# Routing tables of two expert blocks ahead of the expert loop, and shared second products placed later

**Trace summary.** How to read it: one execution, slowest core, us unless ns; L and a number is a source line. 1 busy time by engine, 2 the same in 40 slices (tenths; PEclk the granted TensorE clock), 3 DMA queues, 4 the chain that set the end, 5 groups by cost and what they waited for, 6 DMA issues and landing times.

```text
span 678.1 us, 9755 instructions
## 1 busy us (share of the span) xinstructions
PE 528.8 (78%) x3178; PEld 443.4 (65%) x3182; DVE 439.9 (65%) x928; ACT 366.1 (54%) x893; POOL 235.5 (35%) x234
## 2 busy tenths in 40 slices
PE   4935953357436989999999999787999988998836
PEld 3724842123224989999999887675888766776734
DVE  5949997999997254564444513634888766685516
ACT  1646645345445556766677247322777656676610
POOL 2021001034233211101111231143678787778720
PEclk9985978577855989999999999996999999999979
DMA  8960000028000000000000002000688765776557
GB/s 278 382 228 0 1 0 0 0 71 252 0 1 1 24 23 2 24 25 24 26 0 2 0 1 67 25 1 22 201 240 245 207 186 164 219 218 190 156 199 270
DMA packets 44053, 67.43 MB, mean 99 GB/s; under 512 B 11149, under 2 KB 27142, under 8 KB 43876
## 3 DMA queue, kind: packets, MB, share of 16 engines
q1 hardware_dynamic: 36836, 64.62, 30.0%
q0 software_dynamic: 7168, 2.20, 1.6%
HBM read 66.81 MB, written 17.72 MB: 125 GB/s over the span
## 4 chain that ended last, share of the span: by engine, by line
PE 38%; DVE 27%; DMA 11%; issue 9%; POOL 8%; ACT 5%; SPq 1%; POOLq 0%; DVEq 0%; ACTq 0%
DMA region<-x_rows,region 5%; PE ps L721 5%; PE ps L932 5%; PE ps L890 4%; PE ps L723 4%; PE ps L722 4%; DVE region L1713 3%; POOL region L674 3%; POOL y_rows L683 3%; DMA y_rows<-region 2%; PE ps L1082 2%; DMA region<-y_rows 2%; PE ps L921 2%; PE ps L964 2%; PE ps L904 2%
## 5 line engine op out<-in xcount | busy, mean ns | idle before, releaser
L1713 DVE TENSOR_TENSOR region<-ps,region 32x136 f32<-32x136 f32 x128 | 38.1, 297 | 74.1 <-PE ps L890 72.6
L721 PE MATMUL ps<-nTh,high 128*128 128x272 f32 (+2 forms) x248 | 75.5, 305 | 9.8 <-ACT region L1288 8.7
L674 POOL DMA_INDIRECT region<-x_rows,region x64 | 71.3, 1114 | 34.0 <-issue 15.8
L683 POOL DMA_INDIRECT y_rows<-region x64 | 74.1, 1157 | 19.5 <-issue 12.2
L722 PE MATMUL ps<-nTl,high 128*128 128x272 f32 (+2 forms) x248 | 72.8, 293 | 0.0
L634 POOL COPY region<-region 32x544 f32<-32x544 f32 x32 | 26.1, 815 | 134.3 <-DVE region L1732 132.8
L1082 PE MATMUL ps<-region 88*128 88x256 f32 x256 | 66.5, 383 | 0.0
L1849 DVE TENSOR_TENSOR w_low<-region,high 128x704 fp32r<-128x704 f32 x64 | 56.9, 890 | 12.2 <-ACT high L1388 11.9
L723 PE MATMUL ps<-nTh,pairs_low 128*128 128x272 f32 x192 | 56.5, 294 | 0.0
L721 PEld LDWEIGHTS ps<-nTh,high 128*128 128x128 f32 (+2 forms) x248 | 47.2, 190 | 12.2 <-ACT region L1288 10.2
L1388 ACT ACTIVATE high<-region 128x704 fp32r<-128x704 f32 x64 | 50.4, 787 | 0.7 <-DMA region<-moe_w 0.5
(11 more groups left out here) (247 smaller groups left out, 1374.9 us busy)
## 6 DMA issues: line engine op xcount, KB each, us to landing
region<-moe_w SPq DMA_DIRECT2D x64, 352.0 KB, 3.6
region<-moe_w SPq DMA_DIRECT2D x64, 176.0 KB
y_rows<-zrow SPq DMA_DIRECT2D x1, 6528.0 KB, 24.8
region<-y_rows SPq DMA_DIRECT2D x8, 768.0 KB, 9.2
region<-wqkv SPq DMA_DIRECT2D x8, 384.0 KB, 3.1
region<-ffn_w SPq DMA_DIRECT2D x2, 1024.0 KB, 8.1
region<-patches SPq DMA_DIRECT2D x3, 384.0 KB, 8.3
region<-patches SPq DMA_DIRECT2D x1, 1152.0 KB, 10.7
```

The costliest lines, as they stand in the source:

```text
L674: nc.gpsimd.indirect_dma_start(out=xb[m8], out_offset=None, in_=x_rows, in_offset=bass.IndirectOffsetOnAxis(ap=sloti[:, m8:m8 + 1], axis=0 ...
L683: nc.gpsimd.indirect_dma_start(out=y_rows, out_offset=bass.IndirectOffsetOnAxis(ap=sld[m8], axis=0), in_=yb[m], in_offset=None, bounds_che ...
L721: nc.tensor.matmul(out, parts_a[0], parts_b[0], start=first, stop=False)
L1713: last = V.tensor_tensor(sc[r, s0:s0 + 8, 0:T].rearrange("p (a b) t -> p a b t", a=4), ps[r, 4:8, 0:4 * GW].rearrange("p a (b h t) -> p a ...
```

**Starting point.**

| what | us |
|---|---|
| median of 3 runs | 676.55 |
| lowest, highest | 675.38, 679.25 |
| the profiled execution, its own time | 680.2 |
| its span in the trace | 678.1 |
| TensorE matmuls busy | 528.8 (78%) |
| VectorE busy | 439.9 (65%) |
| ScalarE busy | 366.1 (54%) |
| GpSimd busy | 235.5 (35%) |

**Task.**

```python
def _L1_ffn_ref(x, gate_w, gate_b, w1, w2, w3, ws1, ws2, ws3):
    E = 64; K = 6; CAP = 128
    xf = x.reshape(-1, D)
    scores = softmax(xf @ gate_w.T, axis=-1)
    _, idx = jax.lax.top_k(scores + gate_b, K)
    weights = jnp.take_along_axis(scores, idx, axis=1)
    flat_e = idx.reshape(-1)
    order = jnp.argsort(flat_e)
    ...
    xb = jnp.zeros((E, CAP, D), xf.dtype).at[se, pos].set(xf[tok], mode='drop')
    h = silu(jnp.einsum('ecd,eid->eci', xb, w1)) * jnp.einsum('ecd,eid->eci', xb, w3)
    yb = jnp.einsum('eci,edi->ecd', h, w2)
    ...
    y = jnp.zeros_like(xf).at[tok].add(contrib * wf[:, None])
    z = silu(xf @ ws1.T) * (xf @ ws3.T) @ ws2.T
    return (y + z).reshape(shape)
```

**Patch.** The index table `sloti` holds two blocks instead of one. The tables of block 0 and of block 1 are both made ahead of the loop; inside the loop the table of block b+2 is made during block b, in one piece instead of two halves. The third and fourth second product move behind the rank matmuls, the last three move into the loop (step 3 of blocks 0, 1 and 2), and unit 9 moves ahead of the first place_slots. GpSimd issues three gathers, a multiply, two gathers and two multiplies ahead of the loop. ScalarE loads its tables for Exp after the last logit copy and for Silu right after Exp.

```diff
-        sloti = reg2.cut([P, EB]).bitcast(U32)
+        spare = reg2.cut([P, 1])
+        sloti = reg2.cut([P, 2 * EB]).bitcast(U32)
...
             def gather(e, b, m8):
                 m = m8 % 4
-                pool.wait_ge(s_tab, 2 * b + 1 + m8 // 4)
+                at = EB * (b % 2) + m8
+                pool.wait_ge(s_tab, b + 1)
...
-            gather(0, 0, 0)
-            gather(1, 0, 1)
-            for k in range(9, 3 * CH):
-                gated_shared(k)
-                gather(k - 7, 0, k - 7)
+            for e in range(3):
+                gather(e, 0, e)
+            gated_shared(9)
+            for e in range(3, 5):
+                gather(e, 0, e)
+            gated_shared(10)
+            gated_shared(11)
...
-            second_shared(0)
-            second_shared(1)
-            for k in range(3, 6):
+            second_shared(0, 2)
+            second_shared(1, 3)
+            for k in range(3, 7):
                 shared(k)
-            pe.wait_ge(s_glg, 1)
-            second_shared(2)
             pe.wait_ge(s_mc, 3)
             pe.wait_ge(s_sel, 1)
...
             mm.then_inc(s_before, 1)
-            second_shared(3)
-            shared(6)
+            pe.wait_ge(s_glg, 1)
+            second_shared(2, 4)
+            second_shared(3, 2)
             shared(7)
...
             shared(8)
-            second_shared(4)
+            shared(9)
             place_slots(0)
-            second_shared(5)
-            for k in range(9, 3 * CH):
-                shared(k)
-            for t in range(6, NT):
-                second_shared(t)
+            second_shared(4, 3)
+            pe.wait_ge(s_tab, 1)
+            for c in range(3):
+                spread_groups(5 + c, 1, c)
+            second_shared(5, 4)
+            shared(10)
+            place_slots(1)
+            shared(11)
+            pe.wait_ge(s_sh_ev, 6 * CH)
...
                 if n == 0:
-                    pe.wait_ge(s_h4, NT)
+                    pe.wait_ge(s_h4, 6)
...
-                if m8 in (4, 5, 6) and (n < E - 2 * EB):
-                    q, c = b + 2, m8 - 4
+                if m8 < 3 and 0 <= n < E - 2 * EB:
+                    q, c = b + 2, m8
...
-                if m8 == 1 and (0 <= n < E - EB):
-                    place_slots(b + 1)
+                if m8 == 3 and 0 <= b < 3:
+                    pe.wait_ge(s_val, 3 * b + 5)
+                    second_shared(6 + b, 6)
+                if m8 == 5 and 0 <= n < E - 2 * EB:
+                    if b < 3:
+                        pe.wait_ge(s_h4, 7 + b)
+                    place_slots(b + 2)
...
-                if q == 1:
-                    nc.scalar.activation(gsum[:, 0:1], mhalf[:, 0:1], ACT.Exp)
+            nc.scalar.activation(gsum[:, 0:1], mhalf[:, 0:1], ACT.Exp)
             act.wait_ge(s_glg, 1)
             nc.scalar.activation(lg, lg, ACT.Exp).then_inc(s_gexp, 1)
+            nc.scalar.activation(spare, mhalf[:, 0:1], ACT.Silu)
...
-            def keep_slots(q, half):
+            def keep_slots(q):
+                at, to = EB * q, EB * (q % 2)
+                dve.wait_ge(s_tabps, q + 1)
+                V.tensor_scalar(slotf[:, at:at + EB], ps[:, 6, 0:EB], -1.0, float(SKIP), ALU.mult, ALU.add).then_inc(s_slot, 1)
+                for e in range(at - EB - 2, at - EB):
+                    if e >= 0:
+                        dve.wait_ge(s_got[e % 4], 4 * (e - e % 4) + 16)
+                dve.wait_ge(s_slot, q + 1)
+                V.tensor_scalar(sloti[:, to:to + EB], slotf[:, at:at + EB], 0.0, None, ALU.add).then_inc(s_tab, 1)
...
-            shared_sum(3)
+            shared_sum(2, 4)
             dve.wait_ge(s_rep, 3)
             mask_groups(ps[:, 5:8, :].rearrange("p a b -> p (a b)")[:, 0:N], 0, N)
             best_slots(0)
             widen_slots(0)
-            shared_sum(4)
-            keep_slots(0, 0)
-            keep_slots(0, 1)
-            for t in range(5, NT):
-                shared_sum(t)
+            shared_sum(3, 2)
+            keep_slots(0)
+            shared_sum(4, 3)
+            dve.wait_ge(s_rep, 6)
+            mask_groups(ps[:, 5:8, :].rearrange("p a b -> p (a b)")[:, 0:N], 0, N)
+            best_slots(1)
+            widen_slots(1)
+            shared_sum(5, 4)
+            keep_slots(1)
...
-                if m8 in (2, 6) and (0 <= n < E - EB):
-                    keep_slots(b + 1, m8 // 4)
+                if m8 == 4 and 0 <= b < 3:
+                    shared_sum(6 + b, 6)
+                if m8 == 6 and 0 <= n < E - 2 * EB:
+                    keep_slots(b + 2)
...
-                if m8 == 0 and (0 <= n < E - EB):
-                    best_slots(b + 1)
-                    widen_slots(b + 1)
+                if m8 == 4 and 0 <= n < E - 2 * EB:
+                    best_slots(b + 2)
+                    widen_slots(b + 2)
```

More of the change, by code:

```diff
@@ L674, in gather @@
                 nc.gpsimd.indirect_dma_start(
-                    out=xb[m8], out_offset=None, in_=x_rows, in_offset=bass.IndirectOffsetOnAxis(ap=sloti[:, m8:m8 + 1], axis=0),
+                    out=xb[m8], out_offset=None, in_=x_rows, in_offset=bass.IndirectOffsetOnAxis(ap=sloti[:, at:at + 1], axis=0),
                     bounds_check=last_token, oob_is_err=False).then_inc(s_got[m], 16)
@@ L956, in shared, with second_shared @@
                     mm.then_inc(s_sh, 1)
-            def second_shared(t):
+            def second_shared(t, bank):
                 pe.wait_ge(s_hsh, 3 * -(-min((t + 1) * P, N) // CW))
@@ L963, in second_shared @@
                     w = SIC[ic][1] - SIC[ic][0]
-                    mm = nc.tensor.matmul(ps[0:rows(t), 2 + t % 3, 0:D], hsh[0:w, ic, t * P:t * P + rows(t)],
+                    mm = nc.tensor.matmul(ps[0:rows(t), bank, 0:D], hsh[0:w, ic, t * P:t * P + rows(t)],
                                           shared_w2[0:w, ic, :], start=(ic == 0), stop=(ic == 2))
@@ L1084, in pe_step @@
                     mm.then_inc(s_y, 1)
-                if m8 in (4, 5, 6) and (n < E - 2 * EB):
-                    q, c = b + 2, m8 - 4
+                if m8 < 3 and 0 <= n < E - 2 * EB:
+                    q, c = b + 2, m8
                     if c:
-                        pe.wait_ge(s_val, 3 * q + c - 2)
+                        pe.wait_ge(s_val, 3 * q - 4 + c)
                     else:
-                        pe.wait_ge(s_tab, 2 * b + 3)
+                        pe.wait_ge(s_tab, q)
                     spread_groups(6, q, c)
-                if m8 == 1 and (0 <= n < E - EB):
-                    place_slots(b + 1)
+                if m8 == 3 and 0 <= b < 3:
[5 more added lines that the diff above has]
+                    place_slots(b + 2)
             run_steps(pe_step)
@@ L1760, in _, with shared_sum @@
             low_parts(3, 3, len(groups))
-            def shared_sum(t):
+            def shared_sum(t, bank):
                 r = slice(0, rows(t))
                 dve.wait_ge(s_z, t + 1)
-                V.tensor_tensor(h[r, t, :], ps[r, 2 + t % 3, 0:D], h[r, t, :], ALU.add).then_inc(s_h4, 1)
+                V.tensor_tensor(h[r, t, :], ps[r, bank, 0:D], h[r, t, :], ALU.add).then_inc(s_h4, 1)
             dve.wait_ge(s_logit, 1)
@@ L1772, in _ @@
             V.tensor_tensor(lg, logits, bc(gmx, 2, E), ALU.subtract).then_inc(s_glg, 1)
-            shared_sum(0)
+            shared_sum(0, 2)
             dve.wait_ge(s_gexp, 1)
@@ L1793, in _ @@
             V.tensor_copy(nth16, nth).then_inc(s_xpk, 1)
-            shared_sum(1)
-            shared_sum(2)
+            shared_sum(1, 3)
             dve.wait_ge(s_before, 1)
@@ L1806, in best_slots @@
             def best_slots(q):
-                dve.wait_ge(s_val, 3 * q + 1)
+                dve.wait_ge(s_val, q + 1 if q < 2 else 3 * q - 1)
                 V.max(best8, val).then_inc(s_best, 1)
@@ L1832, in _ @@
             widen_slots(0)
-            shared_sum(4)
-            keep_slots(0, 0)
-            keep_slots(0, 1)
-            for t in range(5, NT):
-                shared_sum(t)
+            shared_sum(3, 2)
[7 more added lines that the diff above has]
+            keep_slots(1)
             def dve_step(n, b, m8):
                 m = m8 % 4
-                if m8 in (5, 6, 7) and n < E - 2 * EB:
-                    q, c = b + 2, m8 - 5
+                if m8 in (1, 2, 3) and 0 <= n < E - 2 * EB:
+                    q, c = b + 2, m8 - 1
                     a, w = c * 512, min(512, N - c * 512)
```

**After the run.** Run time went down by 2.4%.

| what | us |
|---|---|
| median after, 4 runs | 660.21 (659.22 to 662.18) |
| median before, 4 runs | 676.7 (675.38 to 679.25) |
| ratio, 95% interval | 0.9755, 0.9718 to 0.9792 |
| the profiled execution after, its own time | 662.18 |
| its span in the trace | 660.1 |

The kernel is faster by 16.5 us, 2.4%; the interval allows 14 to 19 us. The forecast was 665 us, with 659 to 671 us as the range.

What follows compares the result with a forecast made beforehand. The prediction took GpSimd's gathers and puts to bound the expert loop; 14.7 us moved ahead of the first expert product, less about 1, 2 and 1 us, was summed to 11 to 12 us gained: 665 us, between 659 and 671.

Steps and rivals of the forecast that it cites:

- What sets the end: Expert loop: GpSimd, issuing one gather and one put an expert, is the limit, so the end follows when it gets going.
- Last three shared second products out of the way: Ahead of the first expert product: moved into the loop, they save 2.47 us of waiting and 5.94 us of work.
- Third second product out of the way of the rank matmuls: Ahead of the rank matmuls: its move saves 2.31 us of waiting for GpSimd and 1.53 us of work.
- Tables of the second block: Ahead of the first expert product: spreads and masks go under other work, about 2.5 us; about 1 us of spreads against.
- The 12.80 us wait for the second block's index table: GpSimd ahead of the first put: it waits 12.80 us, until 477.53, so it gets going late.
- one more gather ahead of the first put: GpSimd at loop start: block two's table allows it, 1.3 us with issue, set against TensorE's added products at 1 us lost.
- Offsets of 3 us: Start of the expert loop: roughly 2 us for a half-rate clock and 1 us lost with three second products there.
- an expert start under a half-rate clock: First experts: the start may fall under a half-rate clock, a loss of roughly 2 us.
- three second products in the first blocks: First three blocks: TensorE, nearly full, takes on some 4.5 us; set against one more early gather, 1 us lost.
- The sum: Whole kernel: 14.7 us of pieces, less the losses, gives about 11 to 12 us gained.
- The way to no gain: Early loop: TensorE, weight transfers or low clock over five or six experts undo the gain, 677 us; within half a per cent 0.05.

**Why the prediction was right, and which of its steps were not.**

**What sets the end: right.** The prediction said that GpSimd, with one gather and one put an expert, paces the loop, so that the end moves with the start of the first expert. From the first put to the last took 171.0 us before and 169.7 us after, and 167.9 to 171.0 us in the seven traced kernels with unchanged GpSimd work, while the start of the first put varied by 13.9 us. With 9.4 us of fills added on GpSimd alone the same stretch grew by 8.6 us. That is the main cause of the measured gain of 16.5 us: the first expert's product comes 13.1 us earlier, counted from a common mark ahead of the gate (the start of ScalarE's first table load there), the first put 13.9 us, the end 14.8 us.

**Last three shared second products out of the way (8.4 us): right.** Before, TensorE waited 2.47 us for GpSimd's last multiply and then worked 5.94 us on them ahead of the first expert. This move alone, made on the kernel before, brought the first product 7.95 us forward and the end 9.1 us in the trace; the time was 671.1 us, ratio 0.9934, with an interval that allows 1 to 8 us. Put back in the kernel after, they moved the first product 4.85 us and the end 4.3 us back (668.8 us). The two differ since in the kernel after the first product waits 1.91 us for VectorE in any case (1.10 us with the three put back), and since the three ran in 4.30 us there, at the full granted clock, and in 5.94 us before, where the clock was at 0.50 from 461 to 464 us.

**Third second product out of the way of the rank matmuls (3.8 us): too large for the move; that the sum still came out is luck.** The rank matmuls did begin 3.7 us earlier. But the reordering alone gave 2.3 us, as the prediction left out that the seventh shared unit takes the free place ahead of them: 1.65 us (431.77 to 433.42 us in the trace of the kernel before with only this move) of the 3.84. The other 1.4 us came from ScalarE's table loads, which the prediction left out altogether: with the loads put back in the kernel after, the rank matmuls were 1.4 us later. In the old places the load of Exp stood for 1.28 us between two pairs of logit copies, and TensorE's shared units waited behind the load of Silu; which of the two counts for more wasn't measured.

The Trainium skill (ScalarE: Activation LUTs, What ACT_TABLE_LOAD costs) gives about 1283 ns for the load and 1380 ns for a drain, 2.66 us for a switch. The trace agrees on the load, 1.28 us, and shows no drain at Silu's: the Exp activation that began at 424.38 us ended at 425.06, and the load began at 425.07. Here the measurement decides: a switch took 1.28 us of ScalarE.

**Tables of the second block (about 2.5 us, less 1 us of spreads): right in size, small.** With both reorderings made on the kernel before (the third second product and the last three), but without the tables ahead and the new places of the loads, the first product stood 2.6 us later than in the kernel after. The loads are 1.4 of that, which leaves about 1.2 us. This is a difference and not a run of its own: the tenth shared unit's new place and GpSimd's new order are in it too.

**The 12.80 us wait for the second block's index table, read as GpSimd's late start: wrong.** It looks like the largest item of the page before. But the last steps of that table were made in the loop, so it moved with the loop's start, and the first put needs the result of the first expert, which ScalarE delivered 8.5 us after the first product. The result was there at 478.35 us; the gather behind the wait, the ninth, ended at 478.52, and the put began at 478.82. So all that the late table cost the first put was 0.47 us. With only the last three second products moved, that gather still waited 4.64 us for its table, and the first put came 8 us earlier all the same. The prediction also counted 1.3 us for one more gather ahead of the first put. The ninth gather stands ahead of that put in both programs; what was won is that it now runs before the result is there, and no longer behind it, the same 0.47 us.

**Offsets of 3 us: wrong, and the larger part of why the forecast was 5 us high.** The prediction took off 2 us for an expert start under a half-rate clock, and 1 us net for three second products in the first blocks. The half rate did come: in the kernel after, from 454 to 460 us, by stretches of 2 us (busy time and count of TensorE, its weight loads, VectorE, ScalarE and GpSimd, then the granted clock, the DMA share and GB/s),

```profile
454.00:456.00 2.00, 2.00 (x11) 1.55 (x11) 1.44 (x5) 1.18 (x3) 1.39 (x3) 0.85 0.15 23
456.00:458.00 2.00, 2.00 (x8) 1.18 (x6) 1.86 (x5) 0.76 (x4) 1.66 (x2) 0.50 0.53 160
458.00:460.00 2.00, 2.00 (x12) 1.88 (x12) 1.85 (x4) 1.24 (x4) 0.00 (x0) 0.80 0.60 185
```

but the kernel before had paid for it too, and for longer: its clock was at 0.50 from 468 to 474.5 us. From the first product to the first put it took 8.97 us before and 8.10 us after, and 6.99 us in the kernel with the three products put back, where the first experts had the full clock. So the low clock of the kernel after cost about 1.1 us by the last of these, and against before this stretch got 0.9 us shorter rather than 2 us longer; 0.47 us of that is the gather told above. The products in the loop cost nothing that can be seen: from the first put to the last it took 170.5 us without them and 169.7 with them, and TensorE waited 10.9 us for gathers in that stretch, which leaves room for them.

**The sum.** The terms as the prediction states them give 14.7 less 4, 10.7 us, and not 11 to 12. Without the offsets of 3 us they give 13.7 us, beside 13.1 us at the first product and 14.8 us at the end of the trace. That this is so near is in part luck, as it counts 3.8 us for a move worth 2.3 and nothing for the table loads, 1.4 us. The 1.7 us by which the medians' 16.5 us exceed the trace's 14.8 lie within the interval, and no step shown in the traces accounts for them.

**The way to no gain,** a low clock over the first five or six experts, or a limit by TensorE or the weight transfers in the early loop, didn't happen: the granted clock was back at 1.00 by 460 us, 6.4 us after the first product, and from the first put on the loop took no longer than before.

**What stays open.** The medians of the variants made from the kernel after lie 4 to 5 us further above it than their traces say (three products put back: 8.6 us by the medians, 4.3 us in the trace; table loads: 6.2 and 2.3; fills: 13.4 and 8.6). Part of it is that the profiled execution of the kernel after, 662.18 us, was the slowest of its four, 2 us above their median. And the times scatter: the kernel before, executed 19 times beside the first of these variants, took 669.73 to 683.29 us, and the interval of the kernel after (0.9718 to 0.9792) touches those of the first two variants (0.9789 to 0.9924, 0.9782 to 0.9917). The place of the gate in the trace varies by 5 us from kernel to kernel with TensorE's clock between 200 and 250 us, in code that none of them changed. With four runs of the kernel after, an uneven draw of that is possible, and not shown. Nor is it shown why the stretch from the first put to the last varies by 3 us (167.9 to 171.0), so a shift of the start comes out at the end only to within that.

**What to carry to other kernels.**

When one engine issues a fixed run of work to the end (here 170 us of gathers and puts), the gain of any reordering ahead of it is the shift of what releases its first dependent item, here the first expert's product; count that shift and carry it to the end (here to within 3 us). Work that other engines take over inside such a stretch is free as long as they have waits to fill. A long wait in the pacing engine is worth only what the item behind it could have moved: before pricing the 12.80 us, look at when the put behind it could have started, here 0.47 us earlier. An offset for a low clock belongs in a forecast only for what the kernel before doesn't pay already. And where a piece of work leaves a path, look at what takes its place.

**What the runs showed of the hardware.**

A table load on ScalarE takes 1.28 us whichever way it switches, and can be placed by a one-column activation in a gap, here right behind the last Exp. With a load between the logit copies and one ahead of the fourth shared unit, the rank matmuls began 1.4 us later.

An indirect transfer holds GpSimd for about 1.1 us on average (1115 and 1172 ns before, 1135 and 1121 ns after, for gathers and puts), and the next one starts 0.3 us behind it, so a gather and a put together take some 2.9 us of GpSimd.

TensorE's granted clock near the start of the experts was at its lower level (0.50 of 2.4 GHz, 1.2 GHz) for anything from not at all to about 7 us in a row, in kernels whose orders are nearly alike. The kernel after and the one with the fills have the same order ahead of the first expert, with the first product 40.8 us after the mark in both; by stretches of 0.5 us, the first was at 0.50 from 455.5 to 458.5 us, from 1.9 us behind that product, and the other from 458 to 461 us, from 1.2 us behind it. In the kernel with the three products put back, where TensorE idled 1.10 us ahead of its first product and not 1.9, the clock stayed at 1.00. That idle time alone doesn't tell: with only the rank matmuls moved it was 0.97 us, and the clock was at 0.50 from 464.5 to 467.5 us. The Trainium skill (TensorE: Matmul & The Clock Gate, Part 1: The HAM clock gate) says that the clock is at one of two levels and at none between, and that the number of slow matmuls varies between runs of one kernel. The trace agrees with the first: by stretches of 0.5 us the clock of the kernel after is 1.00 or 0.50 except in the two in which it changes (0.90 and 0.69).
